# Routing stage of a Mamba / mixture-of-experts layer: residual pass on ScalarE, a third of the place and tile marks on GpSimd

### What is the reference?

```python
logits = jnp.einsum('bsh,eh->bse', x, classifier_w)          # x: layernormed
probs = jax.nn.softmax(logits, axis=-1)
_, idx = jax.lax.top_k(probs + e_score_correction_bias, 2)
rw = jnp.take_along_axis(probs, idx, axis=-1) * 1.5
w_full = jnp.sum(jax.nn.one_hot(idx, 12) * rw[..., None], axis=-2)
...
out = jnp.einsum('bse,bseh->bsh', w_full[..., :8], expert_out)
out = out + x * jnp.sum(w_full[..., 8:], axis=-1, keepdims=True)
```

### What was edited?

ScalarE computes the residual with `activation(Identity)`, with scale and offset per token, once VectorE's 24th counted step is done; VectorE goes on to the ranks. Of the 64 pairs, those with q % 3 == 2 (21 of them) are written by GpSimd after VectorE's 69th step, with the same two operations. The four buffers are kept: pair q uses buffer q % 4, and its writer waits until product q - 4 is done. TensorE waits on one of two semaphores. The loops over pairs are unrolled in full on the three engines.

```diff
@@ -1339,9 +1339,14 @@
         ident_ready = sem("ident_ready")
         marks_ready, counted = sem("marks_ready"), sem("counted")
         step = sem("r_step")
-        marked_place, table_mm = sem("marked_place"), sem("table_mm")
+        marked_place, marked_pool, table_mm = sem("marked_place"), sem("marked_pool"), sem("table_mm")
         cleared = sem("cleared_r")
         weighed, w_stored = sem("weighed"), sem("w_stored")
+
+        ZERO_SHARE, PLACED = 24, 69
+
+        def on_gpsimd(q):
+            return q % 3 == 2
 
         block = ctx.enter_context(nc.Block())
 
@@ -1398,6 +1403,16 @@
             nc.gpsimd.affine_select(out=before[:], in_=before[:], compare_op=ALU.is_gt, fill=0.0, base=0,
                                     pattern=[[1, P]], channel_multiplier=-1).then_inc(const_set, 1)
 
+            flat_token = token[:].rearrange("p k h -> p (k h)")
+            hold(pool, step, PLACED, pool_held)
+            for q in range(TOPK * NG):
+                if not on_gpsimd(q):
+                    continue
+                wait_for(pool, table_mm, q - DEEP + 1)
+                nc.gpsimd.tensor_scalar(is_place[:, q % DEEP, :], number[:], place_p[:, q:q + 1], None, ALU.is_equal).then_inc(marked_pool, 1)
+                nc.gpsimd.tensor_scalar(is_tile[:, q % DEEP, :], number[:, 0:TILES], place_t[:, q:q + 1], flat_token[:, q:q + 1],
+                                        ALU.is_equal, ALU.mult).then_inc(marked_pool, 1)
+
         @block.scalar
         def _(act):
             def body(h, u, it, first, last):
@@ -1411,7 +1426,11 @@
             each_of(nc.scalar, DEEP, NG, body)
             act.wait_ge(shifted, 1)
             nc.scalar.activation(probs[:], work[:], ACT.Exp).then_inc(exped, 1)
-
+            act.wait_ge(xn_ready, NG)
+            act.wait_ge(step, ZERO_SHARE)
+            for h in range(NG):
+                nc.scalar.activation(x2[:, h, :], x2[:, h, :], ACT.Identity, bias=square[:, h:h + 1],
+                                     scale=var[:, h:h + 1]).then_inc(ident_ready, 1)
 
         @block.tensor
         def _(pe):
@@ -1442,11 +1461,13 @@
             nc.tensor.matmul(pc[:, 0:NG * NR], ones[:], flat, start=True, stop=True).then_inc(counted, 1)
 
 
-            def fill(q, u, it, first, last):
-                pe.wait_ge(marked_place, 2 * (q + 1))
-                nc.tensor.matmul(table[:, 0:TILES], is_place[:, u, :], is_tile[:, u, :], start=first, stop=last).then_inc(table_mm, 1)
-
-            each_of(nc.tensor, DEEP, TOPK * NG, fill)
+            for q in range(TOPK * NG):
+                if on_gpsimd(q):
+                    pe.wait_ge(marked_pool, 2 * (q // 3 + 1))
+                else:
+                    pe.wait_ge(marked_place, 2 * (q - q // 3 + 1))
+                nc.tensor.matmul(table[:, 0:TILES], is_place[:, q % DEEP, :], is_tile[:, q % DEEP, :], start=q == 0,
+                                 stop=q == TOPK * NG - 1).then_inc(table_mm, 1)
 
         @block.vector
         def _(dve):
@@ -1514,9 +1535,7 @@
             then(nc.vector.tensor_scalar(var[:], var[:], 1.0, None, ALU.add))
             then(nc.vector.tensor_tensor(square[:], ident_w[:], shift[:], ALU.mult))
 
-            dve.wait_ge(xn_ready, NG)
-            for h in range(NG):
-                nc.vector.tensor_scalar(x2[:, h, :], x2[:, h, :], var[:, h:h + 1], square[:, h:h + 1], ALU.mult, ALU.add).then_inc(ident_ready, 1)
+            assert done == ZERO_SHARE, done
 
             dve.wait_ge(counted, 1)
             total = pc[:, 0:NG * NR].rearrange("p (h e) -> p e h", e=NR)
@@ -1569,13 +1588,14 @@
 
             flat_token = token[:].rearrange("p k h -> p (k h)")
 
-            def mark(q, u, it, first, last):
+            assert done == PLACED, done
+            for q in range(TOPK * NG):
+                if on_gpsimd(q):
+                    continue
                 wait_for(dve, table_mm, q - DEEP + 1)
-                nc.vector.tensor_scalar(is_place[:, u, :], number[:], place_p[:, bass.ds(q, 1)], None, ALU.is_equal).then_inc(marked_place, 1)
-                nc.vector.tensor_scalar(is_tile[:, u, :], number[:, 0:TILES], place_t[:, bass.ds(q, 1)], flat_token[:, bass.ds(q, 1)],
+                nc.vector.tensor_scalar(is_place[:, q % DEEP, :], number[:], place_p[:, q:q + 1], None, ALU.is_equal).then_inc(marked_place, 1)
+                nc.vector.tensor_scalar(is_tile[:, q % DEEP, :], number[:, 0:TILES], place_t[:, q:q + 1], flat_token[:, q:q + 1],
                                         ALU.is_equal, ALU.mult).then_inc(marked_place, 1)
-
-            each_of(nc.vector, DEEP, TOPK * NG, mark)
 
             dve.wait_ge(table_mm, TOPK * NG)
             then(nc.vector.tensor_scalar(empty[:], table[:, 0:TILES], 0.0, dummy[:, 0:1], ALU.is_equal, ALU.mult))
```

### What does the profiler show before the change?

One profiled execution on the slowest core, in us unless ns is written; L12 is line 12 of the kernel. 1 busy time (PEld: TensorE's weight loads), 2 busy tenths in 40 slices (PEclk: granted clock), 3 DMA queues, 4 the chain that ended last, 5 costly groups with the idle time before them and its releaser, 6 DMA issues. The chain is left out here.

```text
span 1849.9 us, 31170 instructions
## 1 busy us (share of the span) xinstructions
PE 1570.4 (85%) x8720; PEld 1153.6 (62%) x8721; DVE 1251.1 (68%) x2486; ACT 768.3 (42%) x1716; POOL 916.7 (50%) x1061
## 2 busy tenths in 40 slices
PE   4699999999999999999838988989997945999984
PEld 4678887878777878887624544545555935443431
DVE  5588887788877789788649998998896278000000
ACT  3566676666676667577611111111112300322221
POOL 0154444444444444344547878778883000566653
PEclk9799999999999999999979999999997555999997
DMA  4222212222212222211252111112111294344442
GB/s 172 80 83 88 106 56 90 93 94 93 98 56 89 94 95 102 89 69 67 103 185 88 43 50 50 43 43 57 43 48 70 108 314 162 73 74 79 75 74 46
DMA packets 104471, 163.76 MB, mean 89 GB/s; under 512 B 30192, under 2 KB 56816, under 8 KB 104112
## 3 DMA queue, kind: packets, MB, share of 16 engines
q1 hardware_dynamic: 90832, 134.78, 21.6%
q0 software_dynamic: 9376, 19.55, 5.9%
q10 hardware_dynamic: 4160, 8.39, 1.3%
HBM read 125.91 MB, written 35.74 MB: 87 GB/s over the span
## 5 line engine op out<-in xcount | busy, mean ns | idle before, releaser
L1264 PE MATMUL conv_whole<-kv,toep 128*128 128x512 f32 x640 | 353.9, 635 | 47.8 <-DVE prods L1204 47.8
L820 PE MATMUL ring<-xn_hi,win_hi 128*128 128x256 f32 x1088 | 326.3, 300 | 5.1 <-DVE xn_lo L606 2.6
L820 PE MATMUL ring<-xn_lo,win_hi 128*128 128x256 f32 x1088 | 312.2, 287 | 0.0
L820 PE MATMUL ring<-xn_hi,win_lo 128*128 128x256 f32 x1088 | 311.6, 286 | 0.0
L377 POOL TENSOR_TENSOR yz<-ysum,zs 128x256 f32<-128x256 f32 x128 | 120.2, 939 | 309.8 <-DVE ysum L713 309.8
L619 DVE SCALAR_TENSOR_TENSOR xc<-xraw,convw,xc 128x256 f32<-128x256 f32 x384 | 239.0, 687 | 0.0
L820 PEld LDWEIGHTS ring<-xn_hi,win_hi 128*128 128x128 f32 x1088 | 211.8, 195 | 21.3 <-issue 11.8
L1266 PEld LDWEIGHTS conv_half<-kv,toep 128*128 128x128 f32 x640 | 124.2, 194 | 158.2 <-issue 158.2
L820 PEld LDWEIGHTS ring<-xn_lo,win_hi 128*128 128x128 f32 x1088 | 212.6, 195 | 0.7
L820 PEld LDWEIGHTS ring<-xn_hi,win_lo 128*128 128x128 f32 x1088 | 211.5, 194 | 0.0
L487 ACT ACTIVATE mix<-mix,cum_neg 128x256 f32<-128x256 f32 (+1 forms) x512 | 183.9, 442 | 5.7 <-POOL mix L398 5.3
(11 more groups left out here) (248 smaller groups left out, 3352.6 us busy)
## 6 DMA issues: line engine op xcount, KB each, us to landing
mix<-sums SPq DMA_DIRECT2D x64, 768.0 KB, 5.0
xt<-in_x SPq DMA_DIRECT2D x16, 512.0 KB, 3.2
xr<-in_x SPq DMA_DIRECT2D x16, 512.0 KB, 3.3
x<-xr SPq DMA_DIRECT2D x16, 512.0 KB, 2.8
ke<-in_ctx SPq DMA_DIRECT2D x32, 256.0 KB, 3.3
x<-x ACTq DMA_DIRECT2D x4, 2048.0 KB, 20.3
toep<-padded SPq DMA_DIRECT2D x32, 256.0 KB, 3.1
xn<-xn_r SPq DMA_DIRECT2D x32, 256.0 KB, 2.0
```

What stands on the lines that cost most here:

```text
L820: mm = nc.tensor.matmul(out, l[a], r[b], start=i == 0, stop=i == len(pairs) - 1)
L1264: nc.tensor.matmul(yw[lb][:], toep[:, u, (lb - mb) * P:(lb - mb + 1) * P], kv[:, u, mb, 0:WB], start=mb == 0, stop=mb == lb)
```

### How fast was the old version?

| quantity | value |
|---|---|
| median time of 3 runs | 1855.04 us (1852.62 to 1855.69) |
| profiled execution: time | 1851.85 us |
| profiled execution: span | 1849.9 us |
| busy over the span: TensorE / VectorE / ScalarE / GpSimd | 85% / 68% / 42% / 50% |
| normalizing one 128x512 tile on ScalarE (L1409) | 813 ns, mean of 24 |
| VectorE, `is_place` (L1574), mean of one | 279 ns, x64 |
| VectorE, `is_tile` (L1575), mean of one | 309 ns, x64 |
| VectorE, end of the table to the last token list (L1581 to L1583) | 1566.55 to 1567.37 us |
| first gather of `experts` issued | 1570.04 us |

### What happened to the run time?

Run time went down by 0.65%.

The changed kernel takes 1842.49 us (median of 4 runs, 1840.15 to 1843.18), the kernel before 1853.97 us (4 runs, 1852.62 to 1855.69). The ratio is 0.9935, 95% interval 0.9918 to 0.9953, so 8.7 to 15.2 us less. The forecast was 1843 us.

The account below looks back on a forecast made before the run. The prediction took VectorE's serial chain up to the complete table to set the end, with TensorE equally full during the marks. It summed 1855.0 - 12.9 + 1 = 1843 us, range 1838 to 1850.

Parts of the forecast that it names:

- The main cause: Routing stage: giving the residual pass to ScalarE starts the ranks near 1512.1 instead of 1525.04 us, saving 12.9 us.
- this part counts in full: ScalarE (to about 1537 us) and output stores (until 1543.5) finish before the table near 1553.6, so all 12.9 us count.
- taking marks from VectorE brings nothing: Table of marks: TensorE at half clock needs 0.43 us a pair whoever makes the marks, so moving 21 pairs gains nothing.
- the price of a pair on GpSimd: Marks on GpSimd: two one-input operations should take 0.6 to 0.9 us a pair; 1 us allowed in all.
- the risk: Marks: with four buffers GpSimd may start only after the product four pairs earlier; 0.8 us available before TensorE stalls.
- The sum: Whole kernel: 1855.0 - 12.9 + 1 = 1843 us.
- The other side: Marks: GpSimd's comparisons take over 2 us a pair, costing 18.6 us and ending near 1861 us; chance of slower 0.04.

### Why was the prediction right, and which step missed?

**The main cause: the residual pass left VectorE's serial chain. Confirmed, 12.9 us.** The forecast was that, with the 32 residual operations (14.69 us on VectorE) given to ScalarE, VectorE's next step, the ranks of the picks, would start when TensorE's totals are ready, 12.9 us earlier. From the first maximum of the logits to the copy of the totals the kernel before needs 28.59 us, the changed one 15.65: 12.94 us less. With this move alone the table was finished 12.97 us earlier than in the kernel before (57.13 us after that maximum, not 70.10), and the kernel took 1842.66 us against 1853.61 (ratio 0.993, 0.9905 to 0.9956).

**That this part counts in full. Confirmed.** The forecast was that ScalarE and the output stores would be done before the table. ScalarE's pass was expected to last about 26 us and took 22.66; the last output store was issued at 1545.7 us, and the table of marks was complete at 1558.8 us. What follows the table was the same within 1.7 us in all kernels run (281.7 to 283.4 us to the end of the span).

**That taking marks from VectorE brings nothing, since TensorE needs 0.43 us a pair. Confirmed.** VectorE's pair happened to take as long as TensorE's product at half clock (27.64 us / 64 = 0.43 us), so the old profile showed both engines full. With eight mark buffers in place of four and a quarter of the pairs on GpSimd, VectorE and GpSimd waited 3.2 and 5.9 us for TensorE, and the table still took 27.65 us, against 27.64 before. The old profile's weight loads already said so: 27.4 us of the 27.64, one every 0.21 us. The Trainium skill (Perfetto Trace Analysis, section "Identifying the Most-Contended Engine") advises judging how close TensorE is to its limit by MFU (the share of its peak arithmetic) and by the busy share of its weight loads, and not by the busy share of its matmuls. On the weight loads the trace agrees: matmuls were still counted busy for 30.3 of the 31.12 us of the stalled table, and weight loads for only 28.1.

**The step that missed: the price of a pair on GpSimd, and with it the cost of the split.** The forecast put the two operations of a pair at 0.6 to 0.9 us and allowed 1 us for stalls in all. The pair took 599 + 616 ns = 1.22 us, and the split of the marks between VectorE and GpSimd cost 3.5 us. With the split alone, the residual pass back on VectorE, the table took 31.11 us instead of 27.64 and the kernel 1857.56 us against 1853.61 (ratio 1.002, 1.000 to 1.004; the table shows the loss, the whole time alone would not). The price was taken from a 128x128 addition of two tensors on GpSimd (458 ns) and the belief that one input is cheaper. It isn't so here: the 128x128 mark with one input took 599 ns, and the mark of 72 columns, with two scalar operands per partition, 616 ns. The Trainium skill (GPSIMD Engine Reference, section "Engine selection") calls GpSimd roughly line-rate for one input and about twice slower than VectorE for two. This trace differs: the one-input operations took 599 against VectorE's 302 ns and 616 against 311, twice as long, and for these operations the measurement decides.

The prediction also estimated that GpSimd's pair could take 0.8 us before TensorE stalls. No run had such a pair, but two estimates from the traces put the limit close to it, at about 0.9 us. With four buffers, GpSimd may start when the product four back is done. A product ends about 0.86 us after its marks are there (in the kernel before the last marks end at 1565.65 us, the table at 1566.51), so of the 4 x 0.43 = 1.73 us between two uses of a buffer 0.87 are left. In the changed kernel a pair of 1.20 us that had waited for its buffer kept TensorE waiting 0.28 us, which leaves 0.92. With 1.22 us a pair the three engines fell into a circle of 2.92 us for six products in place of 2.59; only one of the two GpSimd pairs in it came late. With eight buffers, nothing else changed, the circle was gone and the table took 27.59 us. So the mechanism of the risk was the one forecast, and its size was not.

**The sum.** The forecast subtracted 12.9 us and added 1 us. With the measured prices the change is worth 12.9 - 3.5 = 9.4 us; from the first maximum of the logits to the finished table it is 70.10 - 60.76 = 9.34. Against 1853.97 us that gives 1844.6 us; measured were 1842.49. The missing 2 us are within the interval of the measurement (8.7 to 15.2 us less), and nothing in the stage accounts for them. The two profiled executions differ by 8.9 us in span: 9.34 in the stage and 1.21 behind it, less 1.65 by which the changed kernel came to the stage later. So the closeness of the forecast of 1843 us is in part chance: a cost that was put too low and a scatter that went the other way.

**The other side.** The change was to make the kernel slower if GpSimd needed over 2 us a pair. It took 1.22, and the loss was a fifth of the 18.6 us feared. TensorE's clock stayed at 0.50 through the whole table, before and after.

### What carries over to other kernels?

When two engines appear full over the same loop, ask for the pace of each apart before giving work of one to a third: here VectorE's 0.43 us a pair hid TensorE's 0.43 us a product, and the split had nothing to gain. If a slower engine takes every third turn in a ring of buffers, its average rate isn't enough; the ring must be deep enough that one of its turns, start to finish, fits between the freeing of its buffer and the moment the marks are due (here about 0.9 us with four buffers, for a turn of 1.22). A pass whose result only a store needs belongs off the serial chain: 14.69 us of VectorE work moved to an idle ScalarE took 12.9 us off the end, though ScalarE needs 22.66 us for it.

### What did the runs show of the hardware that was not expected?

- GpSimd's comparison of 72 columns with two per-partition scalars and a multiplication took as long as that of 128 columns with one scalar (616 and 599 ns). Whether the second scalar and operation or a fixed part makes up for the fewer columns wasn't tried.
- GpSimd's 72-column operation became longer when the stalls went away: 687 ns on average with eight buffers, against 616 with four (640 with eight buffers and every fourth pair). Contention with VectorE, which then works with fewer pauses beside it, would explain it; that wasn't isolated.
- Up to the routing stage, where all six kernels do the same work, they differed by up to 7.6 us between profiled executions (the first maximum at 1494.97 to 1502.58 us), more than the split is worth. What causes this is open, and one profiled execution of each kernel cannot tell chance from an effect of the program. Only the lengths within the stage, which repeat to 0.15 us, could settle the case.
